# The down projection's wait split in two, and y's transposes moved between h's, in the feed-forward of a decoder layer

### What is the reference?

```python
def _act_quant(x):
    scale = 127.0 / jnp.clip(jnp.max(jnp.abs(x), axis=-1, keepdims=True), 1e-05)
    return jnp.clip(jnp.round(x * scale), -128.0, 127.0) / scale

def _bitlinear(x, w):
    return jnp.einsum('bsi,oi->bso', _act_quant(x), _weight_quant(w))

gate = jax.nn.silu(_bitlinear(x, w_gate))     # 512 -> 2048
up = _bitlinear(x, w_up)                      # 512 -> 2048
return _bitlinear(gate * up, w_down)          # 2048 -> 512
```

### What does the change do?

The down projection waits for one copy of h_t ahead of its first matmul, and for the second copy ahead of its ninth. TensorE's transposes of y (of the tile after) stand between the two halves of the transposes of h, where they stood behind both. The other engines' programs are the same.

```diff
-                pe.wait_ge(h_t_ready, 2 * i + 2)
                 for k in range(FC):
+                    if k % 8 == 0:
+                        pe.wait_ge(h_t_ready, 2 * i + k // 8 + 1)
                     last = mm(down_psum[:], h_t[:, k, :], down_w[:, k, :], start=(k == 0), stop=(k == FC - 1))
                 last.then_inc(down_filled, 1)
...
                 if before:
                     turn_h(i - 1, 0)
+                if ahead:
+                    turn_y(i + 1)
+                if before:
                     turn_h(i - 1, 1)
-                if ahead:
-                    turn_y(i + 1)
                 if here:
                     gate_up(i, p, 3)
```

More of the change, by code:

```diff
@@ L1858, in body @@
                     turn_h(i - 1, 0)
-                    turn_h(i - 1, 1)
                 if ahead:
                     turn_y(i + 1)
+                if before:
+                    turn_h(i - 1, 1)
                 if here:
```

### What does the profiler show before the change?

How to read it: one execution, slowest core, us unless ns; L and a number is a source line. 1 busy time by engine, 2 the same in 40 slices (tenths; PEclk the granted TensorE clock), 3 DMA queues, 4 the chain that set the end, 5 groups by cost and what they waited for, 6 DMA issues and landing times. The chain is left out here.

```text
span 1456.1 us, 29418 instructions
## 1 busy us (share of the span) xinstructions
PE 1384.2 (95%) x10002; PEld 1095.5 (75%) x10042; DVE 977.8 (67%) x1953; ACT 808.8 (56%) x2099; POOL 499.5 (34%) x802
## 2 busy tenths in 40 slices
PE   6899999999999998959999999999995999999998
PEld 5788888888888886559999999999994444444443
DVE  4555556565566654348767776777664899999995
ACT  3566666666666666434344434443441666666665
POOL 4777777777777775200000000000000111111110
PEclk9899999999999999979999999999998999999999
DMA  6656766666666667176755665556534411122211
GB/s 205 162 150 162 179 171 168 160 167 167 167 167 167 163 173 202 50 207 196 225 198 178 197 211 186 176 194 213 177 101 134 161 67 65 65 71 80 65 65 44
DMA packets 110376, 220.43 MB, mean 151 GB/s; under 512 B 12832, under 2 KB 44048, under 8 KB 110320
## 3 DMA queue, kind: packets, MB, share of 16 engines
q1 hardware_dynamic: 110320, 219.70, 52.9%
HBM read 132.61 MB, written 28.31 MB: 111 GB/s over the span
## 5 line engine op out<-in xcount | busy, mean ns | idle before, releaser
L375 ACT ACTIVATE sa_probs<-sa_scores,sa_neg_max 112x224 f32<-112x224 f32 x256 | 118.8, 464 | 121.6 <-DVE sa_neg_max L500 121.6
L290 POOL TENSOR_TENSOR sa_probs<-sa_probs,sa_rsums 112x896 f32<-112x896 f32 x64 | 107.6, 1681 | 110.3 <-DVE sa_rsums L505 110.3
L43 POOL TENSOR_TENSOR rs_tmp<-mean_var,newton 112x2 f32<-112x2 f32 x32 | 6.3, 196 | 389.8 <-DVE mean_var L1218 384.2
L509 DVE COPY sa_probs_t<-sa_turned 112x336 f32<-112x336 f32 x128 | 64.2, 502 | 110.2 <-PE sa_turned L692 110.2
L1623 ACT ACTIVATE ff_gate<-ff_gate_psum,ff_scale_gate 128x512 f32<-128x512 f32 x112 | 74.4, 688 | 99.4 <-PE ff_gate_psum L1822 92.1
L1822 PE MATMUL ff_gate_psum<-ff_gate_w,ff_y_t 128*128 128x512 bf16 x421 | 110.9, 383 | 6.2 <-DMA ff_up_w<-w_ternary 4.8
L1828 PE MATMUL ff_up_psum<-ff_up_w,ff_y_t 128*128 128x512 bf16 x448 | 115.9, 381 | 0.0
L43 POOL TENSOR_TENSOR tile_tmp<-tile_mean_var,tile_newton 128x1 f32<-128x1 f32 x28 | 5.3, 189 | 316.2 <-DVE tile_mean_var L1668 257.6
L692 PE MATMUL sa_turned<-identity,sa_probs 112*112 112x112 f32 x768 | 97.4, 263 | 10.8 <-ACT sa_probs_t L384 8.2
L1344 PE MATMUL ca_bank<-ca_pt_hi,ca_ctx_hi 125*128 125x224 f32 x384 | 106.2, 276 | 1.5 <-DVE ca_pt_lo L1263 1.5
L1848 PE MATMUL ff_down_psum<-ff_down_w,ff_h_t 128*128 128x512 bf16 x435 | 102.0, 383 | 4.7 <-ACT ff_h_t L1633 2.0
(11 more groups left out here) (184 smaller groups left out, 4350.3 us busy)
## 6 DMA issues: line engine op xcount, KB each, us to landing
sa_stacked<-sa_parts SPq DMA_DIRECT2D x512, 112.0 KB, 2.3
ca_ctx_t_raw<-in_context_t SPq DMA_DIRECT2D x32, 750.0 KB, 8.1
ca_ctx_raw<-in_context SPq DMA_DIRECT2D x32, 750.0 KB
sa_w_raw<-in_w_pieces SPq DMA_DIRECT2D x16, 768.0 KB, 5.2
ca_w_piece<-in_w_pieces SPq DMA_DIRECT2D x16, 768.0 KB, 5.0
x_in<-in_x SPq DMA_DIRECT2D x16, 448.0 KB, 4.0
sa_x_res<-in_x SPq DMA_DIRECT2D x16, 448.0 KB, 4.7
x<-sa_x_out SPq DMA_DIRECT2D x16, 448.0 KB, 5.7
```

Of the source, the lines that this page charges most:

```text
L290: nc.gpsimd.tensor_tensor(probs[gp][:, :, 0:2 * T], probs[gp][:, :, 0:2 * T], late, ALU.mult)
L375: nc.scalar.activation(probs[gp][:, h, 0:2 * T], scores[0:T, h, 0:2 * T], ACT.Exp, bias=neg_max[gp][:, G + h:G + h + 1], accum_out=sums[gp ...
L509: nc.vector.tensor_copy(probs_t[gp][:, h, :], turned[1][0:T, 0:3 * T]).then_inc(turned_dve, 1)
```

### How long did it take before?

| | before |
|---|---|
| time, median of 3 runs (lowest, highest) | 1458.66 us (1457.28, 1461.01) |
| profiled execution: its time, its span | 1457.89 us, 1456.1 us |
| TensorE matmul busy | 1384.2 us (95%) |
| VectorE busy | 977.8 us (67%) |
| ScalarE busy | 808.8 us (56%) |
| GpSimd busy | 499.5 us (34%) |

### What did the forecast say?

TensorE's queue was taken to bound the feed-forward, with VectorE the next limit. From 1458.7 us, less 9.2 (two holes, 27 tiles), less 0.9 (last tile), plus 0.5 (added wait): 1449.1 us; forecast 1449 us, between 1446 and 1453 us.

### Did it help?

Faster: a run takes 0.52% less time than it did.

| | before | after |
|---|---|---|
| time, median of 6 runs each (lowest, highest) | 1457.97 us (1456.03, 1461.01) | 1450.89 us (1448.10, 1451.61) |
| ratio after to before | | 0.9948, 95% interval 0.9933 to 0.9963 |
| profiled execution: its time, its span | 1457.89 us, 1456.1 us | 1451.61 us, 1449.8 us |
| start of the first and of the last down projection | 1145.01, 1447.47 us | 1143.16, 1441.13 us |
| so from the first to the last | 302.46 us | 297.97 us |

A turn is measured here from the start of one down projection to the start of the next. The kernel became faster by 7.1 us by the medians. Within the feed-forward the traces show 4.5 us (302.46 - 297.97): 3.0 us in 24 turns and 1.5 us in the last three.

The account below looks back on a forecast made before the run.

Parts of the forecast that it names:

- TensorE sets the pace before the change: Feed-forward: TensorE is busy 39.40 us of 40 us at clock 1.00, so gains must come out of its queue.
- The hole ahead of the down projection closes: TensorE, between up group and down projection: the wait for ScalarE's second copy of h_t goes, 0.24 us a tile.
- y's transposes fit into the wait for h_q: TensorE's transposes: y's two, about 0.11 us, fill the 0.18 us wait for VectorE's h_q, saving about 0.1 us.
- The last tile gains half of the two copies: Last tile, both copies of h_t in the open: it should gain half of 1.92 us, 0.9 us.
- An added wait inside the down projection: Middle of the down projection: the added wait may cost 0.02 us a tile, 0.5 us in all.
- the two holes: TensorE's queue, ahead of the down projection and in the transposes: together 0.34 us for 27 tiles, 9.2 us.
- VectorE has 0.44 us to spare: VectorE, the next limit, idles 0.44 us ahead of h_q's second half, more than a tile is shortened by.
- The strongest way to a slower kernel, a lower clock: Denser TensorE granted 0.95, not 1.00: some 300 us grow by 15 us, ending near 1464 us; slower at all 0.02.

### Why was the prediction right, and where its sum was not?

The main cause of the gain: the down projection no longer waits, ahead of its first matmul, for the second of ScalarE's two copies of h_t. With the split wait alone the kernel took 0.9967 (0.9953 to 0.9981) of the time before and its feed-forward, from the first to the last down projection, 297.99 us in place of 302.46 us; with the whole change it was 297.97 us. The move of y's transposes alone gave 1.0006 (0.9996 to 1.0015). The forecast was 1449 us, between 1446 and 1453 us; the measured time is 1450.89 us. It held, but the sum had a step that failed, the slack of VectorE, and the size came out in part by luck. The feed-forward, where the change lies and from which the sum was built, gave 4.5 and 5.1 us in the two traces of the changed kernel; taken from 1457.97 us before, that alone would end at 1453.5 and 1452.9 us, at the edge of the range. The medians gave 7.1 and 6.7 us, and what the rest of that is was not found.

**TensorE sets the pace before the change: right, with ScalarE's copies as a link.** The chain of work that ended last lay on TensorE for 21% of the span, nearly all of the feed-forward, and the first 24 turns took 11.345 to 11.350 us each. Issuing the load of tile_x (the input of a later tile) early, with nothing else changed, left the turn at 11.352 us. So did moving y's transposes alone: the down projection still waited for both copies, which began as long after the first transpose as before.

**The hole ahead of the down projection closes, 0.24 us a turn: right.** Where nothing else limited the turn (the split wait with the load of tile_x issued early) it went from 11.348 to 11.107 us, 0.241 us.

**y's transposes fit into the wait for h_q, 0.1 us a turn: right in size.** With that same early load the turn fell from 11.107 to 10.993 us by the move, 0.114 us. It pays only where the down projection does not wait for both copies: otherwise the wait there grows by as much.

**The last tile gains half of the two copies, 0.9 us: right.** The last turn, from the start of one down projection to the start of the next, went from 7.66 to 6.75 us.

**An added wait inside the down projection costs 0.02 us a turn: not seen.** The turn of 10.993 us, with the whole change and the load issued early, is 0.355 us shorter than before, more than the 0.34 us of the two holes.

**VectorE has 0.44 us to spare, more than a turn is to be shortened by: this step failed.** The slack was read at one instruction, the second half of h_q (the cast of h to 8 bits). Ahead of another, bn_stats (the start of the layer norm of a later tile), there was hardly any: in the trace before, the load of tile_x had landed only 0.02 to 0.33 us before bn_stats began, 0.15 us in the mean of 24 turns. By these rows a turn could become about 0.15 us shorter, and not 0.34 us, before that load came late. As the turn became shorter, VectorE came to wait for that load in 24 turns, 15.9 us in all, and since the load is issued behind a store that waits for VectorE's x_out (the finished tile), the two form a ring with its own period. After three turns of 11.00 us the ring took over, at 11.256 us in the mean. With the load issued ahead of the store the first 24 turns took 10.993 us in the mean and the feed-forward was 5.6 us shorter. With the change alone TensorE came to wait at h's transposes in place of the down projection (0.97 us from the first transpose to the next gate group in a late turn, 0.74 us before). So that change gave 0.124 us a turn over 24 turns (11.348 to 11.224 us) in place of the 0.34 us of the forecast; within the feed-forward 4.5 us came, where 9.6 us were forecast and 10.1 us came once the ring was broken (302.46 to 292.35 us).

The Trainium skill, "DMA: Bandwidth & Descriptors", section "Rules for kernel authors", says to issue a DMA early and wait on its semaphore late, so that its fixed setup cost overlaps with computing. The traces here agree: with the load issued 13.2 to 13.8 us ahead of bn_stats, in place of 2.6 to 3.2 us, the 15.9 us of waits went to none.

**The strongest way to a slower kernel, a lower clock: it did not come.** The granted clock in the stretch from 1260 to 1300 us is 1.00 before and after.

What stays open: the medians show 7.1 and 6.7 us for the change, the feed-forward in the two traces 4.5 and 5.1 us. The rest of the span, nearly all of it ahead of the feed-forward, took 1151.4 to 1154.8 us in the eight traces (1153.6 us before, 1151.9 us in both of the changed kernel). The feed-forward's first transposes started between 1118.57 and 1121.32 us in the eight traces, and at 1119.29 and 1120.83 us in the two of the changed kernel, although nothing ahead of it was touched; so a difference of 2 us from that part may be scatter, but this was not shown run by run. For the same reason the medians can't tell whether the move adds to the split under the ring (3.7 us for the split alone); the traces say 0.0 and 0.6 us.

### What carries over to other kernels?

When the engine that sets the pace is made faster, walk each of the other engines' programs for a wait that ended only just in time, and do so at every instruction, loads included: an idle time of 0.44 us in one place is no slack if another place, one that shows no wait at all, has only 0.15 us. A row without a wait is not a row with time to spare; compare the issue and the landing of its load with its start.

A load that stands in one queue behind a store inherits the store's wait. If its buffer is free earlier, put it ahead of the store; the gain may be nothing until something else is repaired, as it was here (a ratio of 1.0002 in the kernel before, 5.6 us of the feed-forward after the change). Issuing the store from another engine's queue was not tried.

### What did the runs show of the hardware that was not expected?

On SyncE the time between the issue of the store and that of x_res grows from 0.56 us to 1.03 us once in two turns, where the branch of the loop lies between them, before the change as after it. The store itself is then issued earlier behind the start of x_out (0.78 us in place of 0.92 us), so that the whole way from x_out to the issue of tile_x is 2.42 us with the branch and 2.02 us without; in the mean that is 0.2 us a turn of the ring. It may be part of why the turns of the changed kernel alternate (11.07 and 11.45 us, for instance) while those of the kernel before do not. It is not the only part: with the load issued early the starts of x_out on VectorE, whose program has the same loop, still lie 11.13 and 10.86 us apart in turn.

The record of the instruction that compares and branches is 45 ns on SyncE in the trace; what the rest of the 0.47 us is was not tried. The Trainium skill, "Advanced Engine Details and Errata", section "Control Flow Timing", gives about 108 ns for a compare-and-branch; the record here is shorter than that, and the whole difference between the two issues is larger.
